# Attention with kept scores: order of copies, exponentials and bias additions at the block boundaries

### Which function is being tuned?

```python
q = x @ Wq + bq; k = x @ Wk + bk; v = x @ Wv + bv      # x: 4096 tokens x 512, head 128
scores = einsum('bqd,bkd->bqk', q, k) / sqrt(128)
scores = where(causal, scores, -inf)
out = einsum('bqk,bkd->bqd', softmax(scores), v)
x = layernorm(x + out @ Wo + bo)
```

### Which lines change?

Seven things are done. (1) The products of a block get a marker "exps" ahead of them in the common order, and exponentials are queued by a function of their own, behind the products, so that the copy of the old block's output ("on") stands in ScalarE's list ahead of the next block's exponentials. (2) GpSimd's bias addition ("bo") follows the last subtraction of its block, where it stood at the next block's "gT". (3) The first two tiles of a block are subtracted, exponentiated and multiplied one at a time. (4) The lead of the scores grows from 8 to 10 tiles for blocks before the last but one. (5) The maximum comes ahead of the copy: the copy waits for it, and it waits no longer for the copy. (6) The small factor of the normalisation ("nb") is made by GpSimd from a negated mean ("neg") of VectorE. (7) Outputs leave out steps 0 and 2 of a block where they left out step 1, and the transposes that open stage D ("x") are put earlier.

```diff
--- before.py
+++ after.py
@@ -1073,6 +1073,7 @@
     s.sb("c_apart", [P, 48], F32)
     nm = s.sb("c_nm", [P, 2, CH], F32)
     rl = s.sb("c_rl", [P, CH], F32)
+    neg = s.sb("c_neg", [P, CH], F32)
     w_in = s.sem("c_w_in")
     x_in = [s.sem(f"c_x_in{b}") for b in range(here)]
     spilled = [s.sem(f"c_spilled{b}") for b in range(SPILL)]
@@ -1085,7 +1086,10 @@
 
     def units(i):
 
-        return [(k, 2) for k in range(0, CH * i, 2)] + [(k, 1) for k in range(CH * i, tiles(i))]
+        return [(k, 1) for k in (0, 1) if i] + [(k, 2) for k in range(2, CH * i, 2)] + [(k, 1) for k in range(CH * i, tiles(i))]
+
+    def alone(i, k):
+        return k < 2 or k >= CH * i
 
 
 
@@ -1100,7 +1104,7 @@
         return (Qh32 if w == "Qh" else Ql32)[:, n:n + 2, :]
 
     raws = [("r", i, k) for i in range(NB) for k in range(tiles(i))]
-    points = [(4, 16), (9, 24)] + [(2 * (i + 1) * (i + 2) - 8, 2 * (i + 2) * (i + 3)) for i in range(2, NB - 1)] + [(10 ** 6, len(raws))]
+    points = [(4, 16), (9, 24)] + [(2 * (i + 1) * (i + 2) - (10 if i < NB - 2 else 8), 2 * (i + 2) * (i + 3)) for i in range(2, NB - 1)] + [(10 ** 6, len(raws))]
 
     def wanted(at):
 
@@ -1160,6 +1164,8 @@
     for k in range(CH):
         if k % 2 == 0:
             emit_raws(2)
+        if k == 0:
+            order.append(("exps", 0))
         emit_pv(0, k, 1)
     emit_raws(6)
     order.append(("gT", 1))
@@ -1168,6 +1174,7 @@
     consumed, since = CH, 0
     for i in range(1, NB):
         outputs = [("oT", i - 1)] + [("y", i - 1, c) for c in range(CH)]
+        order.append(("exps", i))
         for u, (k, n) in enumerate(units(i)):
             while made < len(raws) and made < wanted(consumed + n) and emit_raw():
                 pass
@@ -1180,7 +1187,7 @@
             emit_pv(i, k, n)
             consumed += n
             since = since + n if whole_block else 0
-            if outputs and (u != 1 or i == 1):
+            if outputs and (u not in (0, 2) or i == 1):
                 order.append(outputs.pop(0))
                 if not outputs:
                     ended[i - 1] = len(order)
@@ -1209,21 +1216,27 @@
         while to_sub and to_sub[0] <= (i, k + 9):
             x = to_sub.pop(0)
             (dve_order if x in subs_on_dve else pool_order).append(("sub", *x))
+            if x[1] == tiles(x[0]) - 1 and x[0] < NB - 1:
+                pool_order.append(("bo", x[0]))
+
+    def raise_up(i, k):
+
         while to_exp and to_exp[0] <= (i, k + 5):
             act_order.append(("exp", *to_exp.pop(0)))
 
-    for n, name in enumerate(order):
+    pe_order = []
+    for name in order:
         kind, i = name[0], name[1]
+        if kind != "exps":
+            pe_order.append(name)
         if kind == "r":
+            dve_order.append(("max", *name[1:]))
             (dve_order if name[1:] in on_dve else act_order).append(("cp", *name[1:]))
-            dve_order.append(("max", *name[1:]))
             if name[1:] == (1, CH):
                 pool_order.append(("bo", NB - 1))
         elif kind == "gT":
             dve_order.append(("nm", i))
             act_order += [("dm", i, q) for q in range(CH)]
-            if i:
-                pool_order.append(("bo", i - 1))
         elif kind == "bias":
             dve_order.append(name)
         elif kind == "mb":
@@ -1231,8 +1244,11 @@
             to_sub += [(i, k) for k, _ in units(i)]
             to_exp += [(i, k) for k, _ in units(i)]
             soften(i, -3)
+        elif kind == "exps":
+            raise_up(i, -2)
         elif kind == "pv":
             soften(i, name[2])
+            raise_up(i, name[2])
             if name[2] == tiles(i) - 1:
                 act_order.append(("on", i))
                 dve_order.append(("rl", i))
@@ -1247,21 +1263,21 @@
                 later = []
             dve_order += [("y", i, c), ("bs", i, c), ("ba", i, c)]
             if c == CH - 1:
-                dve_order.append(("var", i))
-                later = [([], []), ([("nb", i)], [])] + [([], [("norm", i, c), ("norm", i, c + 1)]) for c in (0, 2)]
-                pool_order.append(("rstd", i))
+                dve_order += [("var", i), ("neg", i)]
+                later = [([], []), ([], [])] + [([], [("norm", i, c), ("norm", i, c + 1)]) for c in (0, 2)]
+                pool_order += [("rstd", i), ("nb", i)]
         if later and (kind == "pv" or i == NB - 1 and kind in ("oT", "y")):
             dve_steps, act_steps = later.pop(0)
             dve_order += dve_steps
             act_order += act_steps
-        counts.append((name, (n + 1, len(act_order), len(dve_order), len(pool_order))))
+        counts.append((name, (len(pe_order), len(act_order), len(dve_order), len(pool_order))))
     dve_order += [x for steps, _ in later for x in steps]
     act_order += [x for _, steps in later for x in steps]
-    counts[-1] = (name, (len(order), len(act_order), len(dve_order), len(pool_order)))
+    counts[-1] = (name, (len(pe_order), len(act_order), len(dve_order), len(pool_order)))
     V = Steps(s.sem("c_dve"), dve_order, 0)
     A = Steps(s.sem("c_act"), act_order, 0)
     L = Steps(s.sem("c_pool"), pool_order, 0)
-    M = Steps(s.sem("c_pe"), order, 0)
+    M = Steps(s.sem("c_pe"), pe_order, 0)
 
     def less_max(i, k):
         return (V if (i, k) in subs_on_dve else L, ("sub", i, k))
@@ -1271,11 +1287,11 @@
 
     banks, uses, free = {}, {}, {}
     n_r = n_m = 0
-    for name in order:
+    for name in pe_order:
         kind, i = name[0], name[1]
         if kind == "r":
             w, n_r = (4, 5)[n_r % 2] if n_r < 4 else n_r % (2 if i < 2 else 3), n_r + 1
-            uses[name] = (V, ("max", *name[1:]))
+            uses[name] = copied(*name[1:])
         elif kind == "gT":
             uses[name] = (V, ("nm", i))
         elif kind == "bias":
@@ -1341,7 +1357,7 @@
         home = place[i, k // 2]
         if home[0] == "x3":
             eng.wait_ge(spilled[home[1] // 2], 16)
-        needs = [(M, ("r", i, k))]
+        needs = [(M, ("r", i, k)), (V, ("max", i, k))]
         if (i, k // 2) in before:
             needs.append((M, before[i, k // 2]))
         elif home[0] == "rows":
@@ -1353,12 +1369,12 @@
             kind, i = name[0], name[1]
             if kind == "sub":
                 k = name[2]
-                wait_for(pool, 0, (A, ("mb", i)), copied(i, k), copied(i, k + (k < CH * i)))
-                if k < CH * i:
+                wait_for(pool, 0, (A, ("mb", i)), copied(i, k), copied(i, k + (not alone(i, k))))
+                if not alone(i, k):
                     both = home_of(place[i, k // 2])
                     nc.gpsimd.tensor_tensor(both, both, mb[i % 2][:, None, :].broadcast_to([P, 2, BT]), ALU.add).then_inc(*L.done(*name))
                 else:
-                    q0 = (k - CH * i) * P
+                    q0 = max(0, k - CH * i) * P
                     row = row_of(i, k)[:, q0:]
                     nc.gpsimd.tensor_tensor(row, row, mb[i % 2][:, q0:], ALU.add).then_inc(*L.done(*name))
             elif kind == "bo":
@@ -1369,6 +1385,9 @@
                 else:
                     wait_for(pool, 0, (prev["A"], ("norm", i, CH - 1)), (prev["M"], ("x2", i, 1)))
                 nc.gpsimd.tensor_tensor(xs[i], xs[i], bo[:, None, :].broadcast_to([P, CH, D]), ALU.add).then_inc(*L.done(*name))
+            elif kind == "nb":
+                wait_for(pool, 0, (V, ("neg", i)), (L, ("rstd", i)), *([(A, ("norm", i - 1, CH - 1))] if i else []))
+                nc.gpsimd.tensor_tensor(nb[:, :], neg[:, :], rstd[:, :], ALU.mult).then_inc(*L.done(*name))
             else:
                 wait_for(pool, 0, (V, ("var", i)))
                 nc.gpsimd.tensor_tensor(rstd[:, :], var[:, :], const["mhalf"][:, 0:CH], ALU.pow).then_inc(*L.done(*name))
@@ -1397,16 +1416,16 @@
                 nc.scalar.activation(dm[:, q * P:(q + 1) * P], ident[:, :], ACT.Identity, scale=nm[:, i % 2, q:q + 1]).then_inc(*A.done(*name))
             elif kind == "norm":
                 c = name[2]
-                wait_for(act, 0, (V, ("nb", i)))
+                wait_for(act, 0, (L, ("nb", i)))
                 nc.scalar.activation(xs[i][:, c, :], xs[i][:, c, :], ACT.Identity, bias=nb[:, c:c + 1], scale=rstd[:, c:c + 1]).then_inc(*A.done(*name))
             else:
                 k = name[2]
                 wait_for(act, 0, less_max(i, k))
-                if k < CH * i:
+                if not alone(i, k):
                     both = home_of(place[i, k // 2])
                     nc.scalar.activation(both, both, ACT.Exp, scale=scale).then_inc(*A.done(*name))
                 else:
-                    row = row_of(i, k)[:, (k - CH * i) * P:]
+                    row = row_of(i, k)[:, max(0, k - CH * i) * P:]
                     nc.scalar.activation(row, row, ACT.Exp, scale=scale).then_inc(*A.done(*name))
 
     def vector_ahead(dve, n):
@@ -1450,8 +1469,6 @@
                     needs.append((M, ("gT", i - 2)))
                 elif i == 0:
```

(17 more changed lines are left out.)

### Where does the old version spend its time?

The page is one execution under the profiler, slowest core; times in us unless marked ns, Lnnn a source line. Parts: engine busy times, 40 slices in busy tenths (PEclk is TensorE's granted clock), DMA queues, the critical chain, the costliest instruction groups (busy, mean ns, idle before and its releaser), DMA issues. The chain is left out here.

```text
span 1556.4 us, 24716 instructions
## 1 busy us (share of the span) xinstructions
PE 1456.5 (94%) x10064; PEld 1062.3 (68%) x10064; DVE 964.7 (62%) x1840; ACT 779.8 (50%) x1099; POOL 327.6 (21%) x198
## 2 busy tenths in 40 slices
PE   8999999999999998999999999978877898889998
PEld 6677777777777775445455555556766687787886
DVE  3355546464635477977877877843666565566665
ACT  4333333333333335886787788734455554542333
POOL 0021112121111132000000000014457456720001
PEclk9999999999999999999999999989888899999999
DMA  7203131203031160010110010015000000021112
GB/s 263 79 27 107 30 104 54 101 33 106 32 102 46 43 209 28 1 55 1 55 55 28 28 55 1 0 41 148 27 28 28 27 1 1 1 85 52 54 55 81
DMA packets 48131, 88.38 MB, mean 57 GB/s; under 512 B 7201, under 2 KB 15009, under 8 KB 46610
## 3 DMA queue, kind: packets, MB, share of 16 engines
q1 hardware_dynamic: 48018, 86.80, 16.5%
HBM read 57.43 MB, written 29.36 MB: 56 GB/s over the span
## 5 line engine op out<-in xcount | busy, mean ns | idle before, releaser
L1004 PE MATMUL psum<-early,high 128*128 128x512 fp8e4 x1024 | 235.7, 382 | 6.9 <-DVE low_r L976 4.2
L1004 PEld LDWEIGHTS psum<-early,high 128*128 128x128 fp8e4 x1024 | 98.9, 99 | 127.5 <-issue 7.8
L411 POOL TENSOR_TENSOR rms<-ms,mhalf 128x16 f32<-128x16 f32 x30 | 87.8, 2926 | 343.1 <-DVE ms L474 343.1
L126 PE MATMUL psum<-Qh_r,Kh 128*128 128x512 f32 (+1 forms) x272 | 113.9, 419 | 14.6 <-DVE c_gm L1459 14.3
L1459 DVE TENSOR_TENSOR c_gm<-psum,c_gm 128x512 f32<-128x512 f32 (+2 forms) x136 | 87.3, 642 | 61.6 <-ACT c_rows L1383 32.2
L1011 PE MATMUL psum<-high,b_act 128*128 128x512 fp8e4 x512 | 115.4, 379 | 1.0 <-DVE Ql_r L981 0.8
L126 PE MATMUL psum<-early_r,high_r 128*128 128x512 f32 x256 | 107.0, 418 | 5.5 <-DVE early_r L437 5.5
L128 PE MATMUL psum<-Qh_r,Kl 128*128 128x512 f32 (+1 forms) x272 | 107.0, 393 | 0.0
L127 PE MATMUL psum<-Ql_r,Kh 128*128 128x512 f32 (+1 forms) x272 | 106.5, 392 | 0.0
L128 PE MATMUL psum<-early_r,low_r 128*128 128x512 f32 x256 | 101.9, 398 | 0.0
L127 PE MATMUL psum<-early_r,high_r 128*128 128x512 f32 x256 | 101.3, 396 | 0.0
(11 more groups left out here) (273 smaller groups left out, 3472.2 us busy)
## 6 DMA issues: line engine op xcount, KB each, us to landing
low<-x_dram SPq DMA_DIRECT2D x9, 1024.0 KB, 5.6
wst<-in_L_ffn_w_gating SPq DMA_DIRECT2D x16, 512.0 KB, 4.5
xs<-in_L_attn_x SPq DMA_DIRECT2D x8, 1024.0 KB, 7.6
high<-x_dram SPq DMA_DIRECT2D x8, 1024.0 KB, 8.1
xt<-in_x_turned SPq DMA_DIRECT2D x7, 1024.0 KB, 4.8
x_dram<-xs SPq DMA_DIRECT2D x7, 1024.0 KB, 4.9
x_dram<-low SPq DMA_DIRECT2D x5, 1024.0 KB, 4.3
wst<-in_L_ffn_w_linear SPq DMA_DIRECT2D x16, 256.0 KB, 4.4
```

Of the source, the lines that this page charges most:

```text
L126: tensor.matmul(out, hi_w, hi_x, start=first, stop=False, skip_group_check=True)
L411: nc.gpsimd.tensor_tensor(rms_of(b, c), ms_of(b, c), const["mhalf"][:, 0:H], ALU.pow).then_inc(*done)
L1004: last = t.matmul(out[:, h, :], w8g[:, tile + k, (2 * m + h) * P:(2 * m + h + 1) * P], x8[:, u, k, :], start=k == 0, stop=k == DC - 1)
```

### How fast was the old version?

| what | value |
|---|---|
| median of three runs | 1553.49 us (1553.38 to 1556.54) |
| the profiled execution, its own time | 1558.12 us |
| its span in the profile | 1556.4 us |
| TensorE matmul busy | 1456.5 us (94%) |
| VectorE busy | 964.7 us (62%) |
| ScalarE busy | 779.8 us (50%) |
| GpSimd busy | 327.6 us (21%) |
| mean granted TensorE clock | 0.964 |

### What was predicted before the run?

The prediction took TensorE's waits at block boundaries, not throughput, as the bound. 22 us for boundaries and 7 us by the clock make 29, plus perhaps 3, less 6 back: net 26 us, so 1527 us, range 1512 to 1542.

### Faster or slower?

The kernel needs nearly the same time, 0.49% less.

The changed kernel takes 1546.45 us (median of 20 runs, 1545.24 to 1551.67) beside 1555.26 us for the kernel before (20 runs, 1552.9 to 1558.71): ratio 0.9951, 95% interval 0.9943 to 0.9958. It is faster by 8.8 us, where 26 us were forecast, and lies outside the range of 1512 to 1542 us. The traces are of executions that took 1558.12 us (before) and 1549.98 us (after), each some 3 us above its median.

The account below looks back on a forecast made before the run.

Parts of the forecast that it names:

- What bounds the kernel: Where the change acts, TensorE waiting at block boundaries, not throughput, was said to bound the kernel.
- The gap in front of the first product: At the 1182 us boundary, TensorE's idle time of 6.29 us was to shrink to some 1.2 us, saving 5 us.
- 22 us for five boundaries: At block boundaries, TensorE's shorter waits were to save 4.5 us at each of 5 boundaries, 22 us.
- 7 us by the clock: After the boundary gaps, first products run at a low clock; shorter gaps were to save 7 us more.
- 3 us from the maximum ahead of the copy and the longer lead: At block boundaries, these two parts were to shorten the wait for the shifts by perhaps 3 us.
- 6 us given back: Cost of 6 us: about 0.6 us more GpSimd work per boundary, the moved small product, and work formerly done in gaps.
- The rival: Score banks released later, as copies wait for maxima: 0.3 us at some 100 tiles, 30 us, ending at 1560; slower 0.05.

Follow-up runs that it names:

- 1530.95: The kernel after with a pair at the front (1522.44 us), with the exponential of tiles 6 and 7 moved ahead of the high part: 1530.95 us, ratio 0.9849.

### Why was the prediction wrong?

The main cause of the small gain is the single tiles at a block's front. The change as a whole is faster by 8.8 us; with the first two tiles taken as a pair again the same kernel took 1522.44 us, 24.0 us less. That is 33 us below the kernel before, more than the 26 us forecast. A third to a half of the 24 us, 8.5 to 11.7 us as measured by moving that exponential alone, comes from one more exponential that the single tiles put into ScalarE's list ahead of the turned output (the old block's transposed output, of which ScalarE copies a high part and VectorE makes a low part).

- **What bounds the kernel: right.** The prediction took the waits of TensorE at block boundaries as what the change acts on. With the output copy put back behind the exponentials the kernel took 1554.99 us, the time of before, and 18.8 us of waiting on the reciprocal came back.
- **The gap in front of the first product: right in direction, too small in what was left.** At the boundary that the forecast was worked out from (1182 us in the trace before, 1190 us in the trace after) it was to shrink from 6.29 to 1.2 us and shrank to 2.53: four normalisations of 128x512 and the output copy occupy ScalarE between 1189.26 and 1192.66 us. The prediction counted one normalisation ahead of the copy in the trace of before, which has two, and took 1182.6 us as the end of the last product, which ended at 1179.75 us; the matmuls up to 1182.45 us are scores. The single tiles were given a good part of the gain; a pair waits 2.96 us at this boundary, so that they bought 0.4 us here, and 9.1 us over all boundaries (16.9 us of such waits with pairs, 7.8 with single tiles).
- **22 us for five boundaries: the sum took removed waits for saved time.** The waits of the products fell by 17.6 us (25.4 to 7.8 us), and all 17.8 us on the reciprocal went, yet the place of the copy, put back alone, is worth 8.5 us in this kernel: in place of the wait on the reciprocal stand 5.0 us more of waits for score copies and 4.8 us on the first exponentials. What it is worth with pairs at the front was not measured.
- **7 us by the clock: some of it came.** Behind the gap at this boundary the first sixteen products still took 3.63 us, against 3.81 before; behind two others they took 2.30 us, against 3.78 and 3.81. Over the whole kernel the matmuls were busy 4.7 us less (1456.5 to 1451.8 us), and the granted clock from 1040 to 1400 us rose from 0.89 to 0.92.
- **3 us from the maximum ahead of the copy and the longer lead: the wait shrank, but the new order of copy and maximum saved no time.** TensorE's wait for the diagonal of the shifts fell from 10.5 to 7.0 us; with the copies ahead of the maxima again it was 8.5 us, and the kernel was no slower.
- **6 us given back: the step that failed.** This term held 0.6 us of GpSimd's extra work per boundary, the moved product and the work that formerly caught up in the gaps, and it was mis-sized. What the single tiles do to the order of the lists was in no term at all: the prediction booked them as a gain, and they alone cost 24.0 us. They put the turned output behind two product steps instead of one, and one more exponential ahead of its high part. That exponential waits for GpSimd's subtraction; the high part waits behind it, VectorE's low part for the high part, the maxima behind the low part, and the score copies for the maxima. TensorE's waits for score copies are 33.6 us, against 13.5 us with pairs (14.3 us for score banks in the kernel before). With that exponential alone moved behind the high part the kernel took 1534.72 us, and those waits were 26.1 us.
- **The rival was not it.** It said that copies waiting for maxima would hold the banks longer and cost some 30 us. With the copies ahead of the maxima again the kernel took 1544.23 us (ratio to before 0.9916, 0.9893 to 0.994), 2.2 us less than the change as a whole. A few microseconds may still be the order's.
- **Not foreseen: the early transposes of stage D.** Put back alone they cost 3.9 us (1550.31 us).

Still open: what makes the other 12.3 us of the single tiles, with the exponential in its better place. The traces show where they lie: from one reciprocal to the next, with the same matmuls in between, blocks 1 to 3 took 32.2, 45.0 and 48.0 us with single tiles and 29.7, 38.2 and 43.2 us with pairs, 14.1 us more; the four blocks behind them took 187.2 and 187.4 us. The boundary near 1190 us, where block 4 starts, is therefore not where the 12.3 us were lost, though its second pair's product, with a finished exponential, stands there behind six score tiles in TensorE's list and starts 10.9 us after that exponential in the kernel after, against 5.05 us and two score tiles with a pair. Those six tiles come from a difference in the lists that was not foreseen: a slot that keeps scores may be used again after six product steps, and two single tiles count as two steps, so that in blocks 2, 3 and 4 a run of six score tiles comes one pair of tiles earlier. Whether it costs anything was not isolated by a run. The longer lead and the place of the bias addition were not undone alone.

### What carries over to other kernels?

When a wait is removed, follow each engine's list past it: the next entry that depends on another engine stops all entries behind it, and with two such engines in a ring (here ScalarE's turned output and VectorE's low part) finished work stays uncollected and banks stay full. Do not put work whose input comes at another engine's pace ahead of work that frees a shared buffer; moving one exponential per block gave 11.7 us here. Measure such a jam by the waits of the engine that sets the time: TensorE's waits for copies were 13.5, 20.0, 26.1 and 33.6 us in kernels of 1522.44, 1530.95, 1534.72 and 1546.45 us, while VectorE's wait for the high part was 46 us in the second and in the last. Price a split into smaller pieces by what it does to the order of everything behind it, not by its first piece: it took 9.1 us from the waits of the first products (0.4 us at the boundary that the forecast was worked out from) and cost 24.0 us in all.

### What did the runs show of the hardware?

The small product of the normalisation, 128x4 elements, was slow on VectorE in the kernel before while GpSimd was busy. The line from the view by lines, 1040 to 1400 us (instructions, busy us, mean ns, idle before), and two of its instances in the timeline:

```profile
L1489 DVE SCALAR_TENSOR_TENSOR c_nb<-c_mv,c_rstd 128x4 f32<-128x4 f32 x7 | 13.8, 1968 | 0.0
```

```profile
1177.07 3.76 DVE L1489 SCALAR_TENSOR_TENSOR c_nb<-c_mv,c_rstd 128x4 f32<-128x4 f32 x1
...
1225.04 0.15 DVE L1489 SCALAR_TENSOR_TENSOR c_nb<-c_mv,c_rstd 128x4 f32<-128x4 f32 x1
```

The instance of 3.76 us ends at 1180.83, right as GpSimd's bias addition of 4.57 us ends (1176.23 + 4.57); the one of 0.15 us has no GpSimd operation beside it. The other five of the seven, of 0.81 to 4.40 us, end within 0.03 us of the end of a GpSimd operation too. After the change GpSimd makes the product in 0.20 us. So the prediction booked as a cost a step that took an operation of 13.8 us in all out of VectorE's list. VectorE's busy time over the whole kernel fell by 3.7 us only (964.7 to 961.0): the negations add 1.2 us, and the bias addition, moved, now runs (1161.07 + 4.57) beside another operation with two inputs in SBUF, which takes 5.05 us where it took 1.41. What the step was worth in the kernel's time was not measured alone.

The Trainium skill, in SBUF — State Buffer, section Who interferes with whom, says that a VectorE instruction with two SBUF inputs contends with a GpSimd instruction that reads SBUF; its section Summary: rules for kernel authors adds that the second of the two to issue is blocked until the first finishes. The trace agrees, with 3.76 us for the instance that starts 0.84 us after a GpSimd operation and ends with it, and 0.15 us without one.
